# Decoder layer on one core: order of the loads and of the first work of TensorE

### Which function is being tuned?

```python
x = x + _L0_attn_ref(_layernorm(x), Wq, Wk, Wv)           # one head, rotated q and k, causal
x = x + _L0_xattn_ref(_layernorm(x), ctx, ctx, mask, ...)  # 16 heads of width 16 over the context
x = x + _L0_ffn_ref(_layernorm(x), w1, conv_w, conv_b, w2) # quantised linear, conv of 3, silu, quantised linear
```

### Which lines change?

The loads stand in one queue in a new order, with x's first block and the context cut in two and the weights of the cross attention cut into Wk/Wv and Wq. The first block is normalised in two halves of two tiles. The plan puts the context's first transpositions and products ahead of and between those of x. TensorE runs 24 transpositions of the identity first. The long fills of GpSimd are cut into tasks (`zp` the far part of the probabilities, `zk` key tokens, `zt` query tokens, `zv` a quarter of the values' padding) that stand in the plan.

```diff
+LN_PARTS = [range(0, 2), range(2, 4)] + [range(c * PER, (c + 1) * PER) for c in range(1, QB)]
+WARM_UP = 24
...
-        add(-2, "ln0 nm0 turn0 turn1 qk1 qk0 v0 v1 ln1 ctx0 ctx1 kv0 kv1 ln2 ln3")
-        add(-1, "nm1 kv2 kv3 turn2 turn3 ctx2 ctx3")
-        add(0, "qk3 qk2 kv4 kv5")
-        add(1, "v2 v3 kv6 kv7 ctx4 ctx5")
-        add(2, "wp0 nm2 kv8 kv9 ctx6 ctx7 kv10 kv11")
-        add(3, "kv12 kp0 turn4 turn5 wq0")
+        add(-2, "ln0 ln1 ctx0 ctx1 nm0 nm1 kv0 turn0 turn1 kv1 qk1 zp0 zp1 kv2 qk0 kv3 v0 v1 ln2 ctx2 ctx3 ln3 ln4")
+        add(-1, "nm2 kv4 kv5 turn2 turn3 zk0 zk1")
+        add(0, "qk3 qk2 kv6 kv7 zk2 zk3")
+        add(1, "v2 v3 ctx4 ctx5 kv8 zt0")
+        add(2, "wp0 nm3 kv9 kv10 ctx6 ctx7 kv11")
+        add(3, "kv12 kp0 turn4 turn5 wq0 zv0 zv1")
...
+        add(14, "zv2 zv3")
...
             rows_of_x(0)
+            rows_of_x(1)
+            sp.dma_start(ctx_sb[:, 0:4, :], ctx_in[0:4 * P, :].rearrange("(t p) d -> p t d", p=P)).then_inc(ctx_first, 16)
+            sp.dma_start(wx_sb[:, :, 1:3, :], wx[:, :, 1:3, :]).then_inc(wkv_loaded, 16)
+            sp.dma_start(wa_sb[:], wa).then_inc(wa_loaded, 16)
+            sp.dma_start(bx_sb[:], bx).then_inc(bx_loaded, 16)
             tables(0)
-            sp.dma_start(wx_sb[:], wx).then_inc(wx_loaded, 16)
-            sp.dma_start(ctx_sb[:, 0:KT - 1, :], ctx_in[0:(KT - 1) * P, :].rearrange("(t p) d -> p t d", p=P)).then_inc(ctx_loaded, 16)
+            rows_of_x(2)
+            sp.dma_start(ctx_sb[:, 4:KT - 1, :], ctx_in[4 * P:(KT - 1) * P, :].rearrange("(t p) d -> p t d", p=P)).then_inc(ctx_loaded, 16)
             sp.dma_start(ctx_sb[0:LAST, KT - 1, :], ctx_in[(KT - 1) * P:S2, :]).then_inc(ctx_loaded, 16)
-            sp.dma_start(bx_sb[:], bx).then_inc(wx_loaded, 16)
+            rows_of_x(3)
+            rows_of_x(4)
+            tables(1)
+            sp.dma_start(wx_sb[:, :, 0, :], wx[:, :, 0, :]).then_inc(wq_loaded, 16)
             sp.dma_start(mask_i[:], mask).then_inc(mask_loaded, 16)
-            rows_of_x(1)
-            tables(1)
-            rows_of_x(2)
-            rows_of_x(3)
...
         def _(act):
-            act.dma_start(wa_sb[:], wa).then_inc(wa_loaded, 16)
...
+                    elif kind == "zp":
+                        pool.wait_ge(normed1, PER)
+                        nc.gpsimd.memset(probs[n][:, near:T], 0.0).then_inc(probs_clear, 1)
+                    elif kind == "zk":
+                        p_steps.then(nc.gpsimd.memset(key_tok[n][:], 0.0))
+                        nc.gpsimd.memset(key_tok[n][:, :, C_ROW:ROWS], C_UNIT).then_inc(tok_clear, 1)
+                    elif kind == "zt":
+                        p_steps.then(nc.gpsimd.memset(q_tok[:], GAIN))
+                    elif kind == "zv":
+                        kts = slice(KT * n // 4, KT * (n + 1) // 4)
+                        nc.gpsimd.memset(values_sb[:, kts, :, W + 1:2 * W], 0.0)
+                        nc.gpsimd.memset(values_sb[:, kts, :, W:W + 1], 1.0)
...
             tasks(PLAN.end[-2])
-            p_steps.then(nc.gpsimd.memset(values_sb[:, :, :, W:2 * W], 0.0))
-            nc.gpsimd.memset(values_sb[:, :, :, W:W + 1], 1.0)
-            for b in range(NFK):
-                nc.gpsimd.memset(key_tok[b][:], 0.0)
-            p_steps.then(nc.gpsimd.memset(q_tok[:], GAIN))
-            for b in range(NFK):
-                nc.gpsimd.memset(key_tok[b][:, :, C_ROW:ROWS], C_UNIT).then_inc(tok_clear, 1)
...
                     elif kind == "ctx":
                         a, b = CTX_GROUPS[n // CH]
-                        pe.wait_ge(ctx_loaded, 32)
+                        if a:
+                            pe.wait_ge(ctx_loaded, 32)
+                        else:
+                            pe.wait_ge(ctx_first, 16)
...
             pe.wait_ge(consts, 9)
+            for n in range(WARM_UP):
+                nc.tensor.transpose(tp[0][:, 0:P], ident[:], ident[:])
             tasks(PLAN.end[-2])
```

More of the change, by code:

```diff
@@ L258, in write @@
         add(7, "kf0 kf1 kh4 kh5 qt0 qt1")
-        add(8, "kf2 kf3 kh6 kh7 q0 q1 nm3")
+        add(8, "kf2 kf3 kh6 kh7 q0 q1 nm4")
         add(9, "kf4 kf5 kh8 kh9 qs0 turn6 turn7")
@@ L366, in aux @@
             return aux_ps[:] if b == 4 else s_ps[:, b * BANK:(b + 1) * BANK]
-        x_loaded = [sem(f"x_loaded{c}") for c in range(QB)]
+        x_loaded = [sem(f"x_loaded{c}") for c in range(len(LN_PARTS))]
         table_loaded = [sem(f"table_loaded{c}") for c in range(QB)]
         wa_loaded = sem("wa_loaded")
-        wx_loaded = sem("wx_loaded")
-        ctx_loaded = sem("ctx_loaded")
+        wkv_loaded, wq_loaded, bx_loaded = sem("wkv_loaded"), sem("wq_loaded"), sem("bx_loaded")
+        ctx_first, ctx_loaded = sem("ctx_first_loaded"), sem("ctx_loaded")
         mask_loaded = sem("mask_loaded")
@@ L420, in tables, with rows_of_x @@
                     sp.dma_start(table[c % 2][:], src[:, c * BANK:(c + 1) * BANK]).then_inc(table_loaded[c], 16)
-            def rows_of_x(c):
-                sp.dma_start(x_sb[:, c * PER:(c + 1) * PER, :],
-                             x[c * BANK:(c + 1) * BANK, :].rearrange("(t p) d -> p t d", p=P)).then_inc(x_loaded[c], 16)
+            def rows_of_x(n):
+                a, b = LN_PARTS[n].start, LN_PARTS[n].stop
+                sp.dma_start(x_sb[:, a:b, :], x[a * P:b * P, :].rearrange("(t p) d -> p t d", p=P)).then_inc(x_loaded[n], 16)
             rows_of_x(0)
+            rows_of_x(1)
[3 more added lines that the diff above has]
+            sp.dma_start(bx_sb[:], bx).then_inc(bx_loaded, 16)
             tables(0)
-            sp.dma_start(wx_sb[:], wx).then_inc(wx_loaded, 16)
-            sp.dma_start(ctx_sb[:, 0:KT - 1, :], ctx_in[0:(KT - 1) * P, :].rearrange("(t p) d -> p t d", p=P)).then_inc(ctx_loaded, 16)
+            rows_of_x(2)
+            sp.dma_start(ctx_sb[:, 4:KT - 1, :], ctx_in[4 * P:(KT - 1) * P, :].rearrange("(t p) d -> p t d", p=P)).then_inc(ctx_loaded, 16)
             sp.dma_start(ctx_sb[0:LAST, KT - 1, :], ctx_in[(KT - 1) * P:S2, :]).then_inc(ctx_loaded, 16)
-            sp.dma_start(bx_sb[:], bx).then_inc(wx_loaded, 16)
+            rows_of_x(3)
+            rows_of_x(4)
+            tables(1)
+            sp.dma_start(wx_sb[:, :, 0, :], wx[:, :, 0, :]).then_inc(wq_loaded, 16)
             sp.dma_start(mask_i[:], mask).then_inc(mask_loaded, 16)
-            rows_of_x(1)
-            tables(1)
-            rows_of_x(2)
-            rows_of_x(3)
             sp.dma_start(cw_sb[:], cw).then_inc(conv_loaded, 16)
@@ L456, in tasks @@
                     if kind == "ln":
-                        part = slice(n * PER, (n + 1) * PER)
+                        part = slice(LN_PARTS[n].start, LN_PARTS[n].stop)
                         act.wait_ge(var1, n + 1)
@@ L558, in _ @@
             near = 3 * P
-            for cols in (slice(0, near), slice(near, T)):
-                for i in range(2):
-                    nc.gpsimd.memset(probs[i][:, cols], 0.0).then_inc(probs_clear, 1)
+            for i in range(2):
+                nc.gpsimd.memset(probs[i][:, 0:near], 0.0).then_inc(probs_clear, 1)
             def rotate(n):
@@ L616, in largest_unit, with moments @@
                 v_steps.then(nc.vector.tensor_scalar(limit[:, column:column + 1], limit[:, column:column + 1], TOP, None, ALU.mult))
[L618 to L621, removed]
+            def moments(n):
+                dve.wait_ge(x_loaded[n], 16)
+                tiles = LN_PARTS[n]
+                part = slice(tiles.start, tiles.stop)
                 for t in tiles:
@@ L628, in moments, with normalise @@
                 nc.vector.tensor_scalar(var_eps[:, part], meanvar[:, part, 1], EPS, None, ALU.add).then_inc(var1, 1)
-            def normalise(c, to, done):
-                part = slice(c * PER, (c + 1) * PER)
+            def normalise(tiles, to, done):
+                part = slice(tiles.start, tiles.stop)
                 v_steps.then(nc.vector.reciprocal(rstd[:, part], std[:, part]))
-                for t in range(PER):
-                    tt = c * PER + t
-                    nc.vector.tensor_scalar(to[:, t, :], x_sb[:, tt, :], meanvar[:, tt, 0:1], rstd[:, tt:tt + 1],
+                for tt in tiles:
+                    nc.vector.tensor_scalar(to[:, tt % PER, :], x_sb[:, tt, :], meanvar[:, tt, 0:1], rstd[:, tt:tt + 1],
                                             ALU.subtract, ALU.mult).then_inc(done, 1)
@@ L653, in keys_values @@
                 if kt == 0:
-                    dve.wait_ge(wx_loaded, 32)
+                    dve.wait_ge(bx_loaded, 16)
                     dve.wait_ge(tail_clear, 1)
@@ L662, in squares @@
             def squares():
-                dve.wait_ge(wx_loaded, 32)
+                dve.wait_ge(wq_loaded, 16)
                 nc.vector.tensor_tensor(wq_square[:], wx_sb[:, :, 0, :], wx_sb[:, :, 0, :], ALU.mult).then_inc(square_ready, 1)
@@ L700, in tasks @@
                         dve.wait_ge(std1, n + 1)
-                        if n:
```

(10 more changed lines are left out.)

### What does the profiler show before the change?

The page is one execution under the profiler, slowest core; times in us unless marked ns, Lnnn a source line. Parts: engine busy times, 40 slices in busy tenths (PEclk is TensorE's granted clock), DMA queues, the critical chain, the costliest instruction groups (busy, mean ns, idle before and its releaser), DMA issues. The chain is left out here.

```text
span 948.5 us, 17927 instructions
## 1 busy us (share of the span) xinstructions
PE 838.0 (88%) x7058; PEld 369.9 (39%) x7058; DVE 722.0 (76%) x1368; ACT 652.2 (69%) x1170; POOL 200.3 (21%) x263
## 2 busy tenths in 40 slices
PE   5698988999889789999999999999999999757665
PEld 2355565556556323323222322232232222235453
DVE  2645754554443889999999999999999994759973
ACT  1122441331223399999999999999999999946786
POOL 2420223000000000032233213330101000550664
PEclk9899999999999799999999999999999999969998
DMA  8000000000000100000000000000000000000002
GB/s 286 22 23 1 1 2 1 0 1 1 1 0 1 72 19 2 2 2 1 2 2 2 2 2 2 2 2 2 2 2 2 2 2 1 2 0 1 1 12 78
DMA packets 8561, 13.29 MB, mean 14 GB/s; under 512 B 989, under 2 KB 6814, under 8 KB 8222
## 3 DMA queue, kind: packets, MB, share of 16 engines
q1 hardware_dynamic: 8334, 11.36, 3.5%
q10 hardware_dynamic: 144, 0.79, 0.3%
HBM read 9.92 MB, written 2.10 MB: 13 GB/s over the span
## 5 line engine op out<-in xcount | busy, mean ns | idle before, releaser
L1311 ACT ACTIVATE xprobs<-xs_ps 128x512 f32<-128x512 f32 x805 | 428.3, 596 | 25.5 <-PE xs_ps L1452 12.2
L1339 DVE TENSOR_REDUCE part_max<-m_ps 128x1 f32<-128x512 f32 x704 | 426.8, 680 | 12.9 <-PE m_ps L1428 10.9
L1463 PE MATMUL xo_ps<-xprobs,values_sb 128*32 128x256 f32 (+1 forms) x3328 | 269.1, 394 | 15.4 <-ACT outT L1287 6.8
L1452 PE MATMUL xs_ps<-q_feats,key_feats 52*128 52x512 f16 x805 | 242.1, 385 | 5.4 <-ACT xprobs L1311 3.9
L1428 PE MATMUL m_ps<-key_feats,q_feats 50*128 50x512 f16 x704 | 215.7, 384 | 0.0
L1463 PEld LDWEIGHTS xo_ps<-xprobs,values_sb 128*32 128x32 f32 (+1 forms) x3328 | 67.5, 108 | 153.8 <-ACT xprobs L1311 129.7
L1452 PEld LDWEIGHTS xs_ps<-q_feats,key_feats 52*128 52x128 f16 x805 | 53.3, 94 | 174.6 <-ACT xprobs L1311 140.1
L528 ACT ACTIVATE probsT<-tp 128x512 f32<-128x512 f32 (+3 forms) x43 | 23.4, 544 | 133.0 <-PE tp L928 133.0
L942 PE MATMUL o_ps<-v_sb,probsT 128*128 128x256 f32 x302 | 78.5, 386 | 3.2 <-DVE x_sb L768 3.2
L942 PEld LDWEIGHTS o_ps<-v_sb,probsT 128*128 128x128 f32 x302 | 52.9, 190 | 14.9 <-issue 6.7
L761 DVE TENSOR_REDUCE neg_row<-s_ps 128x1 f32<-128x129 f32 (+15 forms) x16 | 20.6, 1290 | 45.4 <-PE s_ps L920 45.4
(11 more groups left out here) (251 smaller groups left out, 1069.5 us busy)
## 6 DMA issues: line engine op xcount, KB each, us to landing
x_sb<-x_dram SPq DMA_DIRECT2D x4, 512.0 KB, 8.5
out_dram<-x_sb SPq DMA_DIRECT2D x8, 256.0 KB, 2.1
ctx_sb<-ctx_in_dram SPq DMA_DIRECT2D x1, 1536.0 KB
cos_sb<-cos_dram SPq DMA_DIRECT2D x4, 256.0 KB, 5.0
sin_sb<-sin_dram SPq DMA_DIRECT2D x4, 256.0 KB, 5.4
q_feats<-max_rows SPq DMA_DIRECT2D x64, 2.0 KB
w1f<-w_dram SPq DMA_DIRECT2D x1, 1024.0 KB, 5.7
w2f<-w_dram SPq DMA_DIRECT2D x1, 1024.0 KB, 7.8
```

Of the source, the lines that this page charges most:

```text
L1311: nc.scalar.activation(probs[n % 2][0:keys, h, :], score_bank(r, k, h)[0:keys, :], ACT.Exp, scale=1.0 / GAIN).then_inc(exps_done, 1)
L1339: nc.vector.tensor_reduce(parts[:, t, h, c:c + 1], bank[:], AX.X, ALU.max).then_inc(max_read, 1)
L1452: nc.tensor.matmul(score_bank(r, k, h)[0:keys, :], key_feats[half, (r % GROUPS * HG + h) // 2, k * P:k * P + keys], q_feats[r % GROUPS][ha ...
L1463: last = nc.tensor.matmul(o_ps[h * 32:(h + 1) * 32, cols], values_sb[0:keys, k, g * HG + h, :], probs[n % 2][0:keys, h, cols], start=k == ...
```

### What were the times without the change?

| What | Before |
|---|---|
| time, median of 3 (lowest to highest) | 952.02 us (951.96 to 953.07) |
| profiled execution: its time, its span | 950.49 us, 948.5 us |
| TensorE, VectorE, ScalarE, GpSimd busy | 838.0, 722.0, 652.2, 200.3 us |
| mean granted TensorE clock of the run | 0.972 |
| granted clock at 25-30, 30-35, 35-40, 40-50 us | 1.00, 0.75, 0.57, 1.00 |
| DMA rate at 0-5, 5-10, 10-15, 15-20 us | 194, 336, 355, 357 GB/s |

### Faster or slower?

Run time went down by 1.7%.

The changed kernel took 935.67 us, median of 4 runs (935.25 to 936.29), against 951.99 us (950.42 to 953.07, 4 runs) for the kernel before on the same chip. The ratio is 0.983, with a 95% interval of 0.9813 to 0.9847: 16.3 us faster. The profiled execution took 936.29 us and has a span of 934.5 us.

What follows compares the result with a forecast made beforehand. The first 50 us were taken as bound by TensorE and what it waits for. Terms 2.5 - 1 + 0.7 + 2.5 + 5.5 + 2.5 + 2.6 = 15.3 us gave 936.7 us, 931 to 943 eight times in ten.

Steps and rivals of the forecast that it cites:

- start of the first real work: TensorE's head: context transposes start some 2.5 us earlier than the first work before, which came at 10.91 us.
- wait for the first copies of the context: Behind the first context transposes: copying them to feed the first product costs about 1 us.
- wait for the first block's copies: First block of x: key/value products fill TensorE's waits for copies and rotations, 0.7 us gained.
- first eight projection products: TensorE's first projections: eight products take 6.30 us, about 2.5 us of it slow pace; full pace saves that.
- the context's wait: Context's first products: their 5.46 us wait for transposes' copies, queued on ScalarE behind a root, goes; 5.5 us gained.
- eight context products behind it: Behind the context's wait: eight products run slowly, 6.21 us, 2.5 us too long; that is gained.
- wait for the second block's rows: Second block of x: TensorE's 2.62 us wait for its normalisation goes, 2.6 us gained.
- time saved early should reach the end: After the head: TensorE is busy 19.42 of 20 us from 60 to 80 us, so earlier savings last.
- the moved fills lie where GpSimd is idle: GpSimd's fills, moved in the plan: they were claimed to fall in its idle time; no size given.
- The warm-up: TensorE's start: 24 products take at most 6.5 us, from 2.8 to between 8 and 9 us; then full pace.
- The way to slower: Attention rounds: spread fills hold VectorE 3.5 us each, some four times, and the earlier start is lost; 956 us; slower 0.03.

### Why was the prediction right?

**The main cause.** The kernel became 16.3 us faster because TensorE's waits in the first 50 us were filled with work that was ready, and the slow stretches behind those waits went with them. Ahead of VectorE's reduction of the largest key, where every kernel has done the same projections, TensorE stood idle for 22.9 us before and 7.4 after; the warm-up takes up 5.2 us of the difference, the other 10.4 are won. Products and transpositions that no longer run slowly bring 5.9 us more. The lead there is 93.03 - 76.55 = 16.48 us. What filled the waits is the order of TensorE's work, context first and context products between the projections, fed by loads in that same order. With the old order of the work put back alone the kernel took 947.46 us instead of 935.67; with the old order of the loads alone, 945.47 us; and the kernel before with these two parts and nothing else took 942.97 us, 8.7 us less than before. The moved fills and the warm-up come on top: the changed kernel took 941.77 us with the fills put back and 940.23 without the warm-up.

**The sum held.** 936.7 us was forecast and 935.67 measured. Term by term, in TensorE's timeline:

| Term | Forecast, us | Measured, us |
|---|---|---|
| start of the first real work | +2.5 | +2.9 (10.91 to 8.01) |
| wait for the first copies of the context | -1.0 | -0.74 |
| wait for the first block's copies | +0.7 | +0.69 |
| first eight projection products | +2.5 | +2.7 (6.30 to 3.60) |
| the context's wait | +5.5 | +4.55 (5.46 to 0.91) |
| eight context products behind it | +2.5 | +2.5 (6.21 to 3.7) |
| wait for the second block's rows | +2.6 | +2.6 (2.62 to none) |
| sum | +15.3 | +15.2 |

Three terms were not in the sum: a wait of 0.95 us ahead of the context's transpositions in the kernel before, which is gone; transpositions that ran slowly, the first eight in 1.9 us (10.91 to 12.85), where the first eight of the changed kernel took 1.2 (8.01 to 9.22); and, the other way, a wait of 0.79 us for the copies of later context tiles, which only the changed kernel has (at 55 us). With them the sum is 16.1 of the 16.48 us.

**What was luck.** The changed kernel waits 1.71 and 0.41 us near 66 us, and the next four products run at full pace (1.96 us). With the fills put back, without the warm-up, and with the fills moved alone, the same pair of waits was followed by a slow stretch of 1.5 to 1.7 us. The forecast had no term for it, and why it stayed away here is open.

**What bounds the kernel after the head.** It was said that time saved early should reach the end because TensorE is nearly always busy from 60 us on. It did: 16.48 us at 76 us, 16.3 us in the timed runs. Where TensorE's pace fell later on, some was lost: with order and loads alone, the lead shrank from 11.9 to 10.2 us across four products that ran slowly at 143 us, and in the changed kernel's trace 1.2 us went at a granted clock of 0.55 near 229 us; the two traces end 14.0 us apart.

**The fills.** The forecast took the wait of 5.46 us ahead of the context's first products as wholly gained. It named GpSimd's fill of values as the source: beside it stands VectorE's `var_eps` (variance plus a constant), ScalarE's root waits for `var_eps`, and the copies of the context's transposes stand behind the root. ScalarE's rows of the kernel before bear this chain out; `var_eps` ends at 32.94 us and the fill at 32.92:

```profile
32.98 0.20 ACT L459 ACTIVATE std<-var_eps 128x4 f32<-128x4 f32 x1 [5.61 <-DVE var_eps L628]
33.09 0.58 ACT L476 ACTIVATE ctxT<-aux_ps 128x512 f32<-128x512 f32 x1
```

But moving the fills is the smaller part of what was gained there. With the fills moved and nothing else changed, the wait fell from 5.46 to 3.54 us, as the next fill met the same operation (1.73 us instead of 3.65); with the fills put back into the changed kernel, it rose from 0.91 to 2.83. That is 1.92 us both times. The other 2.63 us of the 4.55 gained came with the rest of the change, of which the order of the work is the part that counts: with the old order alone put back the wait is 3.74 us. It was also said that the moved fills lie where GpSimd is idle; one of them still meets `var_eps` in the changed kernel (1.20 us instead of 0.17), and the wait that is left, 0.91 us, is one for the root and the two copies behind it. It is nearly all of the 0.95 us by which that term was sized too high.

**The warm-up.** Forecast to end between 8 and 9 us and to hold the full pace through the copies. It ended at 8.2 (2.84 + 5.38), and the first four products behind it took 1.98 us, against 3.78 without it. Its 4.8 us in time hold 1.5 us of the slow stretch named above, and the context took 1.2 us longer to land in the trace without it, so its own worth is probably less.

**The way to slower** did not come: fills spread over the rounds would have had to hold VectorE 3.5 us each, four times. (Its price of 956 us is not the sum of its terms: 936.7, four times 3.5 and the 2.5 us of the earlier start make 953.) The lead is still 16.48 us at 76 us and, in the traces, 16.5 at 173 us, when all of them have run.

**Not settled.** Order and loads can't be fully parted: the changed kernel with the old order of the work also waits 2.27 us for weights that stand late in the queue, so its loss of 12.1 us holds some of that mismatch. The halves of the first block were not tried alone; with the block whole, its rows were there 3.9 us before TensorE wanted them, so their part here should be close to nothing.

### What carries over to other kernels?

Find the waits of TensorE in the head and ask for each which ready work could stand there, then order the loads by that list; the two orders are one change, and putting back either one lost 10 us or more of it here. Count a long wait at more than its length: waits of 2.70, 2.83, 3.54, 3.74 and 5.46 us were each followed by products at a slow pace, which cost 1.7 to 3.1 us more. The length alone does not decide it: a wait of 2.62 us in the kernel before was not followed by one, and one of 1.14 us was followed by one in one kernel and not in two others. Fills on an idle engine are not free when an operation that others wait for stands still beside them; its mark in the trace is a duration many times that of its siblings (`var_eps`, 3.65 us beside 0.17).

### What did the runs show of the hardware?

- The same short wait was followed by a slower clock in some kernels and not in others. In the changed kernel the last context transposition waits 1.71 us and the next four products 0.41 us, and these take 1.96 us (timeline of the changed kernel):

```profile
66.55 0.25 PE L845 MATMUL s_ps<-ident,ctx_sb 65*128 65x65 f32 x1 [1.71 <-DVE values_sb L667]
67.21 1.96 PE L853 MATMUL s_ps<-wx_sb,ctxT 128*128 128x512 f32 x4 [0.41 <-DVE values_sb L667]
```

  Without the warm-up the same two waits (1.72 and 0.41 us) are followed by four products in 3.49 us, with the fills put back by four in 2.94, and with the fills moved alone by eight in 5.37; in the kernel before eight take 3.67. With order and loads alone, four products behind a wait of 1.14 us took 3.60 us, where the kernel before and the changed kernel, with the same wait, took 1.95. What decides it was not tried; it makes sums of this kind uncertain by about 1.7 us for each such stretch.
- A warm-up of 24 transpositions of a constant was enough to raise TensorE's pace: 1.98 us for the four products behind it, 3.78 without. A wait of 6.18 us behind it undid this: four products in 3.78 us at a granted clock of 0.50 (1.2 GHz) from 12 to 21 us. At the very start of a run the granted clock does not tell the pace: without the warm-up it reads 1.00 from 10.7 to 14.3 us, where the four products took 3.78.
- The same load came at different times. In four traces with the same loads in the same order, the first four context tiles were issued at 1.7 us and took 5.0 us to land in the changed kernel, 4.9 with the old order of the work, 6.0 with the fills put back and 6.2 without the warm-up. Behind a warm-up until 8 us the difference is hidden; without one TensorE waited for the load until 8.09 us, which is part of what the warm-up seemed to be worth.
- A `tensor_scalar` on four elements per partition took 0.17 us alone, and 1.20, 1.73, 3.13 and 3.65 us beside GpSimd's fills. In these four rows it ended within 0.03 us of the end of a fill, though it had started 0.2 to 0.8 us before that fill. With the fills put back, the four statistics that started behind it took 2.90 us instead of about 1.40, and the normalisation beside later fills 2.40 instead of 1.38.
